# A graph layer's one-hot look-up: steps written out, and each one-hot row evicted once and doubled by transfers

### Which function is being tuned?

```python
h_mod = einsum('bnme,ed->bnmd', concat(h_i, h_j), W_pre) + b_pre   # = p[n] + q[m]
mask  = (adj > 0)[..., None]
mean  = einsum('bnm,bnmd->bnd', adj, h_mod) / deg
var   = relu(einsum('bnm,bnmd->bnd', adj, h_mod * h_mod) / deg - mean * mean)
mx    = max(where(mask, h_mod, -1e9), axis=2)      # over the neighbours m
mn    = min(where(mask, h_mod,  1e9), axis=2)
m     = concat([mean, mx, mn, sqrt(var + eps)])
m_all = concat([m, m * (log_deg / 4.86), m * (4.86 / log_deg)])
y     = x + concat([x, m_all]) @ W_post + b_post
out   = layernorm(y)
```

### What was edited?

The loop is gone: all 35 steps are written out on every engine. The one-hot rows are computed without their copies: a row of 128 partitions now holds four groups, once each, so there are 13 such rows (`QUADS`), evicted to a new tile `one_hot` in 7 fills (`HFILLS`), in every second slot. Eight transfers from SBUF to SBUF for each of two parts (rows 0 to 5 and 6 to 12) then copy each group's 32 partitions to two places in `hot`, which the look-ups read. `one_hot` has one buffer, `hot` two. The two accumulators become one tile, whose space the signs use while they are loaded.

```diff
+QUADS = G // 4
+HFILLS = -(-QUADS // 2)
+SPLIT = 3
+COPIES = 8
...
-        hot = [sb(f"hot{i}", [P, R, N], F32R) for i in range(2)]
-        acc = [sb(f"acc{i}", [P, 2, 2, N]) for i in range(2)]
+        one_hot = sb("one_hot", [P, QUADS, N])
+        hot = [sb(f"hot{i}", [P, 2, QUADS, N], F32R) for i in range(2)]
+        acc = sb("acc", [P, 2, 2, 2, N])
...
-            for s in range(LOOP_FIRST):
-                one_step(s, s % 4, has(s))
-            with eng.Fori(0, LOOP_TRIPS) as i:
-                for u in range(UNROLL):
-                    one_step(UNROLL * i + (LOOP_FIRST + u), u, "PQMZ")
-            for s in range(B, B + 3):
-                one_step(s, s % 4, has(s))
+        def steps(one_step):
+
+            for s in range(B + 3):
+                one_step(s, s % 4, "".join(n for i, n in enumerate("PQMZ") if 0 <= s - i < B))
...
+            def double(b, c, part):
+
+                first, end = (0, 2 * SPLIT) if part == 0 else (2 * SPLIT, QUADS)
+                if part == 0:
+                    wait(sp, s_round, FILLS * (b - 1))
+                sp.wait_ge(s_hot, HFILLS * b + (SPLIT if part == 0 else HFILLS))
+                for j in range(4):
+                    for half_ in range(2):
+                        rows = ROWS * (j % 2) + S * half_
+                        sp.dma_start(hot[c % 2][rows:rows + S, j // 2, first:end, :].bitcast(F32),
+                                     one_hot[S * j:S * (j + 1), first:end, :]).then_inc(s_dup[part], 16)
...
+            for s in range(B + 4):
+                if s + 2 < CHUNKS:
+                    load_chunk(s + 2)
+                if s + 2 < B:
+                    load(s + 2, s % 4)
+                if 1 <= s <= B:
+                    double(s - 1, (s - 1) % 4, 0)
+                if s >= 4:
+                    store(s - 4, s % 4)
+                if 1 <= s <= B:
+                    double(s - 1, (s - 1) % 4, 1)
...
             def hot_rows(b, c, f):
-                wait(pe, s_hot, FILLS * b + f - 1)
-                for r in range(2 * f, 2 * f + 2):
-                    last = pe.matmul(ps_hot[(c + f) % 2][:, r % 2, :], sign[:, r % RH, :], mask[c % 2][:, r // RH, :],
-                                     start=True, stop=True)
+                wait(pe, s_hot, HFILLS * b + f - 1)
+                for q in range(2 * f, min(2 * f + 2, QUADS)):
+                    to = ps_hot[(c + f) % 2][:, q % 2, :]
+                    halves = sorted({4 * q // GH, (4 * q + 3) // GH})
+                    for k in halves:
+                        last = pe.matmul(to, sign[:, q + k, :], mask[c % 2][:, k, :], start=k == halves[0], stop=k == halves[-1])
                 last.then_inc(s_hot_ps, 1)
...
             def look_up(b, c, f):
-                wait(pe, s_hot, FILLS * b + f + 1)
+                if f in (0, 2 * SPLIT):
+                    pe.wait_ge(s_dup[f > 0], 16 * COPIES * (b + 1))
...
-                                         hot[c % 2][rows, r, :], start=True, stop=True)
+                                         hot[c % 2][rows, r % 2, r // 2, :], start=True, stop=True)
...
-                    if "Q" in has:
-                        hot_rows(q, c - 1, f)
+                    if "Q" in has and f % 2 == 0:
+                        hot_rows(q, c - 1, f // 2)
...
             def hot_copy(b, c, f):
-                wait(act, s_hot_ps, FILLS * b + f + 1)
-                if f == 0:
-                    wait(act, s_round, FILLS * (b - 1))
-                nc.scalar.activation(hot[c % 2][:, 2 * f:2 * f + 2, :], ps_hot[(c + f) % 2][:], ACT.Relu,
+                wait(act, s_hot_ps, HFILLS * b + f + 1)
+                if f in (0, SPLIT):
+                    wait(act, s_dup[f > 0], 16 * COPIES * b)
+                n = min(2, QUADS - 2 * f)
+                nc.scalar.activation(one_hot[:, 2 * f:2 * f + n, :], ps_hot[(c + f) % 2][:, 0:n, :], ACT.Relu,
                                      bias=hot_bias[:, 0:1]).then_inc(s_hot, 1)
```

More of the change, by code:

```diff
@@ L51 @@
 FILLS = R // 2
+QUADS = G // 4
+HFILLS = -(-QUADS // 2)
+SPLIT = 3
+SIGNS = QUADS + 1
+COPIES = 8
 TFILLS = -(-R // 4)
@@ L63 @@
 TAB_SLOTS = (6, 7, 8, 9, 10, 11)
-STORE_LAG = 6
 DEG_SMALL = 4
@@ L69 @@
 assert 2 ** TREE == N
-LOOP_FIRST, UNROLL = 8, 4
-LOOP_TRIPS = (B - LOOP_FIRST) // UNROLL
 def constants():
-    sign = np.zeros((P, RH, TILES, 2, S), np.float32)
-    for g in range(GH):
-        for i in range(min(K, P - K * g)):
+    sign = np.zeros((P, SIGNS, 4, S), np.float32)
+    for g in range(G):
+        place = g // 4 + (g >= GH)
+        for i in range(min(K, P - K * (g % GH))):
             for s in range(S):
-                sign[K * g + i, g // TILES, g % TILES, :, s] = 1.0 if s >> i & 1 else -1.0
+                sign[K * (g % GH) + i, place, g % 4, s] = 1.0 if s >> i & 1 else -1.0
     bias = np.array([[1.0 - bin(s % S).count("1")] for s in range(P)], np.float32)
@@ L95, in pna_layer @@
         ident_r = sb("ident_r", [P, P], F32R)
-        sign_f = sb("sign_f", [P, RH, P])
-        sign = sb("sign", [P, RH, P], BF16)
+        sign = sb("sign", [P, SIGNS, P], BF16)
         hot_bias = sb("hot_bias", [P, 1])
@@ L126, in pna_layer @@
         tableT = [sb(f"tableT{i}", [P, R, P], F32R) for i in range(2)]
-        hot = [sb(f"hot{i}", [P, R, N], F32R) for i in range(2)]
-        acc = [sb(f"acc{i}", [P, 2, 2, N]) for i in range(2)]
+        one_hot = sb("one_hot", [P, QUADS, N])
+        hot = [sb(f"hot{i}", [P, 2, QUADS, N], F32R) for i in range(2)]
+        acc = sb("acc", [P, 2, 2, 2, N])
+        sign_f = acc[:].rearrange("p i j r n -> p (i j r n)")[:, 0:SIGNS * P]
         folded = sb("folded", [P, 2, N])
@@ L189, in pna_layer @@
         s_tabT = sem("tableT_ready")
-        s_hot = sem("hot_ready")
+        s_hot = sem("one_hot_ready")
+        s_dup = [sem(f"hot_doubled{i}") for i in range(2)]
         s_uv = sem("uv_ready")
@@ L215, in wait @@
         def wait(eng, s, value):
-            if not isinstance(value, int) or value > 0:
+            if value > 0:
                 eng.wait_ge(s, value)
@@ L224, in at @@
         def at(s, n):
[L226 to L232, removed]
-            for s in range(LOOP_FIRST):
-                one_step(s, s % 4, has(s))
-            with eng.Fori(0, LOOP_TRIPS) as i:
-                for u in range(UNROLL):
-                    one_step(UNROLL * i + (LOOP_FIRST + u), u, "PQMZ")
-            for s in range(B, B + 3):
-                one_step(s, s % 4, has(s))
+            return s == n
+        def steps(one_step):
+            for s in range(B + 3):
+                one_step(s, s % 4, "".join(n for i, n in enumerate("PQMZ") if 0 <= s - i < B))
         x_rows = x.rearrange("b (p t) d -> b p t d", t=H)
@@ L291, in _ @@
                 sp.dma_start(dst, src).then_inc(s_const, 16)
-            sp.dma_start(sign_f[:].rearrange("p r c -> p (r c)"), sign_in).then_inc(s_sign_in, 16)
+            sp.dma_start(sign_f, sign_in).then_inc(s_sign_in, 16)
             load_chunk(0)
@@ L423, in z_nodes @@
                     wait(pe, s_z, b)
-                    wait(pe, s_msT, min(b + 2, B) if isinstance(b, int) else b + 2)
+                    wait(pe, s_msT, min(b + 2, B))
                     if "Q" in has:
@@ L474, in _ @@
             pe.wait_ge(s_fill, FILLED)
-            steps(pe, one_step)
+            steps(one_step)
         @block.scalar
@@ L517, in uv_copy @@
                     last = nc.scalar.activation(uv[c % 2][:, t].rearrange("p a d -> p (a d)"), ps_b[:, t * P:(t + 1) * P],
-                                                ACT.Copy, scale=deg_inv[:, bass.ds(H * b + t, 1)])
+                                                ACT.Copy, scale=deg_inv[:, H * b + t:H * b + t + 1])
                 last.then_inc(s_uv, 1)
@@ L542, in start_acc @@
                 wait(act, s_fold, 2 * (b - 1))
-                nc.scalar.activation(acc[c % 2][:], ps_main[c % 2][:], ACT.Copy).then_inc(s_acc0, 1)
+                nc.scalar.activation(acc[:, c % 2], ps_main[c % 2][:], ACT.Copy).then_inc(s_acc0, 1)
             def z_copy(b, c):
@@ L573, in convert_signs @@
                 act.wait_ge(s_sign_in, 16)
-                nc.scalar.activation(sign[:], sign_f[:], ACT.Copy).then_inc(s_signs, 1)
+                nc.scalar.activation(sign[:].rearrange("p r c -> p (r c)"), sign_f, ACT.Copy).then_inc(s_signs, 1)
             def logs(a, b, degrees):
@@ L607, in one_step @@
                         tableT_copy(q, c - 1, T_SLOTS.index(f))
-                    if "Q" in has:
-                        hot_copy(q, c - 1, f)
+                    if "Q" in has and f % 2 == 0:
+                        hot_copy(q, c - 1, f // 2)
                     if "P" in has and f == 2:
@@ L625, in _ @@
             act.wait_ge(s_fill, FILLED - 1)
-            steps(act, one_step)
+            steps(one_step)
         @block.vector
@@ L648, in take_round @@
                     wait(dve, s_acc, (FILLS - 1) * b + r - 1)
-                a = acc[c % 2][:]
+                a = acc[:, c % 2]
```

(14 more changed lines are left out.)

### What did one profiled run look like?

One profiled execution on the slowest core, in us unless ns is written; L12 is line 12 of the kernel. 1 busy time (PEld: TensorE's weight loads), 2 busy tenths in 40 slices (PEclk: granted clock), 3 DMA queues, 4 the chain that ended last, 5 costly groups with the idle time before them and its releaser, 6 DMA issues.

```text
span 733.2 us, 16069 instructions
## 1 busy us (share of the span) xinstructions
PE 624.2 (85%) x4419; PEld 431.9 (59%) x4419; DVE 604.8 (82%) x713; ACT 561.8 (77%) x1194; POOL 401.7 (55%) x561
## 2 busy tenths in 40 slices
PE   4888888889888798987988878887989879888984
PEld 3556665666665566665666656555666656665663
DVE  3898799887999779997899959997799969999674
ACT  4887788876888778887988858887788879888540
POOL 3488678446555446653555664554466634556511
PEclk9698899887999979999999989999899999999655
DMA  7522200000000000000000000000000000000000
GB/s 218 189 98 75 80 22 23 10 14 23 24 23 24 17 7 22 21 22 23 15 21 8 22 23 21 22 22 16 7 22 21 22 23 18 8 0 4 4 4 7
DMA packets 20104, 22.80 MB, mean 31 GB/s; under 512 B 3412, under 2 KB 11732, under 8 KB 20052
## 3 DMA queue, kind: packets, MB, share of 16 engines
q1 hardware_dynamic: 20052, 22.26, 10.0%
HBM read 20.15 MB, written 2.10 MB: 30 GB/s over the span
## 4 chain that ended last, share of the span: by engine, by line
PE 46%; issue 20%; ACT 18%; DVE 10%; ACTq 1%; POOL 0%; DVEq 0%; POOLq 0%
PE ps_main L407 14%; PE ps_a L376 9%; PE ps_hot L363 7%; ACT hot L503 7%; DVE acc L650 6%; PE ps_b L432 4%; DVE best L662 3%; ACT tableT L509 3%; ACT parts L537 3%; PE ps_b L428 2%; PE ps_b L429 2%; PE ps_a L357 2%; PE ps_b L350 2%; PE ps_b L388 1%; ACT y_sq L555 1%
## 5 line engine op out<-in xcount | busy, mean ns | idle before, releaser
L650 DVE TENSOR_TENSOR acc<-ps_main,acc 128x1024 f32<-128x1024 f32 x384 | 468.2, 1219 | 102.9 <-PE ps_main L407 74.4
L503 ACT ACTIVATE hot<-ps_hot,hot_bias 128x512 fp32r<-128x512 f32 x416 | 285.5, 699 | 12.1 <-PE ps_hot L363 11.8
L407 PE MATMUL ps_main<-hot,tableT 64*128 64x256 f32 x1664 | 222.4, 348 | 22.0 <-DVE acc L650 20.6
L407 PEld LDWEIGHTS ps_main<-hot,tableT 64*128 64x128 f32 x1664 | 133.4, 198 | 113.0 <-issue 59.1
L509 ACT ACTIVATE tableT<-ps_a 128x512 fp32r<-128x512 f32 (+1 forms) x224 | 127.1, 567 | 92.9 <-PE ps_a L376 88.8
L363 PE MATMUL ps_hot<-mask,sign 128*128 128x256 bf16 x832 | 173.2, 293 | 6.3 <-ACT hot L503 4.2
L806 POOL TENSOR_TENSOR parts<-table,parts 128x832 fp32r<-128x832 f32 x64 | 133.8, 2105 | 35.8 <-ACT parts L537 35.8
L824 POOL TENSOR_TENSOR result<-y_out,rstd 128x128 f32<-128x128 f32 x32 | 13.2, 413 | 240.5 <-DVE rstd L667 240.5
L376 PE MATMUL ps_a<-ident_r,parts 128*128 128x128 f32 x832 | 117.3, 264 | 27.3 <-ACT tableT L509 22.0
L376 PEld LDWEIGHTS ps_a<-ident_r,parts 128*128 128x128 f32 x832 | 86.2, 144 | 76.1 <-ACT tableT L509 42.1
L640 DVE TENSOR_TENSOR table<-table,ps_b 128x52 f32<-128x52 f32 (+2 forms) x192 | 82.5, 431 | 15.3 <-PE ps_b L350 15.0
(11 more groups left out here) (85 smaller groups left out, 651.5 us busy)
## 6 DMA issues: line engine op xcount, KB each, us to landing
adj_in<-in_adj_dram SPq DMA_DIRECT2D x32, 256.0 KB, 2.6
adj_all<-in_adj_dram SPq DMA_DIRECT2D x8, 1024.0 KB, 5.5
x_in<-in_x_dram SPq DMA_DIRECT2D x32, 64.0 KB, 1.8
out_dram<-result SPq DMA_DIRECT2D x32, 64.0 KB, 1.6
sign_f<-in_sign_dram SPq DMA_DIRECT2D x1, 832.0 KB, 4.9
w_ms<-in_L_gnn_W_post_dram SPq DMA_DIRECT2D x2, 48.0 KB
w_mx<-in_L_gnn_W_post_dram SPq DMA_DIRECT2D x2, 48.0 KB
w_fold<-in_L_gnn_W_post_dram SPq DMA_DIRECT2D x2, 48.0 KB
```

The source lines that it names most:

```text
L407: last = pe.matmul(ps_main[(c + f) % 2][:, j, r % 2, :], tableT[c % 2][rows, r, :], hot[c % 2][rows, r, :], start=True, stop=True)
L503: nc.scalar.activation(hot[c % 2][:, 2 * f:2 * f + 2, :], ps_hot[(c + f) % 2][:], ACT.Relu, bias=hot_bias[:, 0:1]).then_inc(s_hot, 1)
L650: nc.vector.tensor_tensor(a, ps_main[(c + r) % 2][:], a, ALU.max).then_inc(s_acc, 1)
```

### How long did it take before?

| what | value |
|---|---|
| time, median of 3 runs | 728.22 us (722.7 to 729.12) |
| span of the profiled execution | 733.2 us |
| TensorE (PE) busy | 624.2 us, 85% |
| VectorE (DVE) busy | 604.8 us, 82% |
| ScalarE (ACT) busy | 561.8 us, 77% |
| GpSimd (POOL) busy | 401.7 us, 55% |
| moved by DMA | 22.80 MB, the main queue 10.0% of 16 engines |

### What was predicted before the run?

VectorE was taken to set the pace at about 20 us a batch. From 728 us, minus 37 for the holes, minus 10 for halved one-hot work, plus 20 for transfers, gave 701 us; 8 times in 10 between 672 and 752.

### What happened to the run time?

Slower: a run takes 7.1% more time than it did.

The kernel became slower: 779.31 us (median of 4 runs, 774.04 to 815.48) against 728.47 us before. The ratio is 1.071, with a 95% interval of 1.063 to 1.078. The executions of kernels that spend time at half clock scatter by some per cent, so the ratios leave out the longest ones.

A forecast was written before the change was run, and what follows sets the result against it.

The forecast's parts named there:

- the halved one-hot work: 13 of 26 evictions' worth on ScalarE and 12 of 26 matmuls on TensorE go: 0.3 us a batch, 10 us gained.
- The holes: Gaps about every four batches, where the four-batch loop jumps back; writing steps out removes six at 5 to 7 us: 37 us.
- The transfers: Added SBUF copies doubling the one-hot rows, 3.4 MB a batch: charged 0.6 us a batch, 20 us with the start.
- the second part of a batch: 1.83 MB copied after the last eviction, needed by the seventh look-up: 9.6 us at the large load's rate, 9.8 us available.
- The other side: Doubling transfers at 160 GB/s take 21.3 us, a batch 23 us, the kernel 777 us; slower by over 1% given 0.26.

### Why was the prediction wrong?

**The main cause.** The change takes 12 of 26 one-hot matmuls a batch from TensorE; TensorE then loses its full clock for a part of every batch, and at half clock it, not VectorE, sets the pace. With 12 matmuls whose results are overwritten put back, and the doubling transfers left out, the kernel took 716.99 us; with the transfers left out alone, 763.71 us. And the kernel before with its steps written out went from 698.65 to 741.25 us (728.94 in its shortest execution) when nothing but 12 one-hot matmuls a batch was left out. By the ratios to the kernel before that is 1.040 against 0.987 and 1.017 against 0.963: both times over 5%, some 39 us. Beside the transfers the same matmuls are worth less: putting them back there brought 1.071 to 1.034, some 27 us. So the change is slower by two causes that overlap, the lost clock (27 to 39 us) and the transfers (22 to 34 us, below); the first is the one that the prediction had with the wrong sign.

**The step that failed.** The prediction counted the halved one-hot work on TensorE and ScalarE as a gain of 0.3 us a batch, 10 us in all. It has the wrong sign: on TensorE it is a loss of some 39 us, and on ScalarE it gave nothing that can be seen (with the matmuls put back and the transfers left out a full batch took 20.2 us, against 20.0 with all evictions). In the kernel before, TensorE was busy 17.82 of 20 us at a granted clock of 1.00, and the sum had no term for a change of that clock. With the matmuls gone the mean granted clock went from 0.916 to 0.776. In an ordinary batch TensorE was busy 3.06 of 4 us near the end, and in the next 4 us the mean clock was 0.60; four look-up matmuls went from 0.50 to 0.80 us. Where the clock, of 2.4 GHz at full and 1.2 GHz at half, stayed at half for a whole batch, that batch took 27.50 us with TensorE busy 27.39. The Trainium skill, TensorE: Matmul & The Clock Gate, section "HAM oscillation — how this bites in real kernels", describes a matmul kernel whose clock falls back each time TensorE waits for its next transfer. The trace agrees that the clock falls back again and again, but not that it takes a wait for a transfer: without the doubling transfers the clock was as low as 0.801 to 0.808, and after the first 60 us TensorE's longest wait in the kernel after was 2.3 us, for ScalarE. How much idle time it takes was not tried.

**The holes.** Writing the steps out was to bring 37 us, six holes at 5 to 7 us. That held but for its size: with the steps written out alone the kernel took 698.65 us, 30 us less, which is at most 5 us a hole. Its batches run back to back at 20 us and full clock. The Trainium skill, Runtime: NRT & Kernel Launch, section "Instruction fetch mechanics", says that a taken branch to instructions that are not yet fetched stalls until they are. The hole before, 4.00 us in which ScalarE waited for nothing but issue, and its going with the loop agree with that; no run here shows the fetch itself.

**The transfers.** They were charged 20 us, with 9.6 us for the second part of a batch against 9.8 us allowed. The term was too small once TensorE has its matmuls: with the one-hot fills computed twice, leaving out the transfers brings the ratio from 1.034 to 0.987, about 34 us. Part of that comes by way of the clock, which was 0.874 to 0.906 with them and 0.916 to 0.930 without; how large a part stays open. In a batch at full clock of that kernel the second part took 11.7 us from its first issue to the look-up that waits for it, 157 GB/s, where the prediction had 191 GB/s (1,024 KB in 5.5 us). Issuing its eight transfers one after the other took 7.01 of the 11.7 us. The Trainium skill, SBUF — State Buffer, section "Door 1: The DMA port swizzle (why [64,N] ≈ [32,N])", says that 32 partitions reach only half the ports, and has 189 GB/s for 1 MiB. Each transfer here has 32 partitions; but with several of them and the loads under way the windows show 230 and 240 GB/s, more than that figure, so the ports are not shown to be what made the term too small. In the kernel after the change, some of the cost hides behind the half clock: leaving out the transfers alone brings 1.071 to 1.040, about 22 us.

**The other side.** The prediction's strongest way to a slower kernel was that transfers at 160 GB/s would pace each batch at 23 us and make the time 777 us. That this is close to the measured 779.31 us is luck. Without the transfers the kernel still took 763.71 us; with the transfers kept and TensorE's matmuls put back, where that mechanism would have to show, it took 754.44 us, and its batches at full clock 20.4 to 21.8 us.

**The sum as measured**, by ratios to the kernel before: written out 0.963; less TensorE work, with the clock that it loses, +0.053; transfers on top of that +0.031; the rest, 0.024, is what separates the kernel with both undone (0.987) from the one written out alone. Together 1.071. In the other order the transfers are +0.047 and the lighter TensorE +0.037. Of the rest, which was 20 us between the two profiled executions, 6.5 us lie in the step that doubles the first batch's rows, where the first look-up starts after a wait of 8.89 us with those transfers under way, 4.0 us in the seven steps behind it, and 9.4 us in the 22 steps behind those: 0.2 us a step and three spells of lowered clock. Which part of the change makes the full batch 0.2 us longer stays open.

### What carries over to other kernels?

Before taking work off an engine that doesn't set the pace, look at what its clock rests on: TensorE here was the second busiest engine, and its spare work kept its clock up. Where TensorE is among the busiest engines, read its granted clock in short windows before and after. And a change that has two parts should be timed in parts: here one part alone gave 3.7%, and the rest cost 10.8%, almost three times as much.

### What did the runs show that was not expected?

- Overwritten matmuls paid: 12 useless one-hot matmuls a batch, about 0.29 us each, made the kernel faster by 25 us beside the transfers (779.31 to 754.44) and by 47 us without them (763.71 to 716.99), by medians.
- TensorE does not always get its full clock back, although the profile shows it almost without idle time: in a 27.50 us batch it was busy 27.39 us and the granted clock was 0.50 throughout.
- Issue itself slowed: the load of a batch's adjacency took 0.33 us on the queue before the change and 1.06 us behind eight doubling transfers, at a DMA share near 1.0; the eight took 7.01 us.
- VectorE's fold of the accumulator rose from 1328 to 1888 ns on the mean, and stayed at 1894 ns without transfers, so the transfers did not slow it. It goes with TensorE's clock: with 12 matmuls a batch left out of the written-out kernel, and nothing else, it rose from 1287 to 1999 ns. With fills computed twice and no transfers it took 1.28 us in the batches at full clock, and 2.08 us in one whose opening had run at 0.50 (358 to 362 us). By what way stays open. Part of it is paid back by the next operation, which fell from 855 to 587 ns.
